# Row maxima from packed three-product strips, in a two-layer attention and mixture-of-experts kernel

## Chip, cores and metric

One core of one Trainium2 chip runs the whole program. The metric is the device time of one launch in microseconds (us); less is better. Engines are called TensorE (PE in the rows), VectorE (DVE), ScalarE (ACT), GpSimd (POOL) and SyncE (SP, which issues most transfers).

## What is computed

The input x is 16 batches of 512 tokens of 128 values. Four blocks follow one another, each `x = x + block(layernorm(x))`: attention with a relative position bias, a top-2 mixture of 8 experts, attention without bias, and the same mixture again. Attention, with 16 heads of 8 values:

```python
q, k, v = heads(x @ Wq + bq), heads(x @ Wk + bk), heads(x @ Wv + bv)
scores = einsum('bhqd,bhkd->bhqk', q * scale, k)      # + 8 * rel_bias[bucket(k - q)] in the first
out = einsum('bhqk,bhkd->bqhd', softmax(scores, axis=-1), v).reshape(B, S, 128) @ Wo + bo
```

The mixture blocks aren't touched by the change.

## The kernel before

`attention_phase` runs twice (names that begin with aa_ for the first, ab_ for the second). It works on one batch per step, in a software pipeline of four stages. In step s the stage "front" is at batch s+2, "A" at s+1, "B" at s and "tail" at s-1. A step has 16 slots, one per head, and each engine has its own program over the slots. Steps -2 to 0 and 13 to 16 are written out; steps 1 to 12 are a loop of six passes over two steps, with a branch back after each pass. So step 14 has no front, and step 15 has neither front nor A.

- **front**: the layernorm's last part (`normalize`, L641, VectorE, slot 0), four transposes (xT), projections q, k and v on TensorE into the one PSUM bank `spare`. ScalarE reads q and k and splits each, with GpSimd (`rests` L604, `last_part` L609), into three bf16 parts (q_high L538, q_mid L543 and so on). SyncE stores the parts to DRAM (L409) and reloads them as `q_stack` and `k_stack` (L385, L388), 72 rows per head that hold all nine products of parts. The stacks are double-buffered, one pair per batch in flight, and loaded in two halves of eight heads.
- **A**: the row maxima. Per slot, four matmuls of 96 rows x 512 columns (L510) fill the four banks of `a_ps`, and VectorE takes two of them at a time with `reduce_max` (L750). In slots 2 and 9 TensorE transposes half of the maxima (max_hi, max_lo); VectorE negates and splits them in four operations (L655, L659, L663, L666), and SyncE stores them as three more rows of the stack (L394). B of slot 0 and of slot 8 waits for that.
- **B**: the scores again, now transposed and with the maxima subtracted: four matmuls per slot of 99 rows x 512 columns (L518) into the two banks of `b_ps`, each followed by an exponential on ScalarE (L589) into `probs`. Tile c may start when the exponential of tile c-2 is done. In the first attention GpSimd then multiplies the head's probabilities by a bias table (`band`, L625 and L627).
- **the value products** (L494) run a quad of heads behind: eight fp32 instructions per slot, four heads side by side at output partitions 0, 32, 64 and 96. In slots 1 to 3 of each four they stand between the second and third matmul of B, in slots 0, 4, 8 and 12 behind the fourth, and there the first of a quad waits for the quad's last exponential (or band).
- **tail**: the sums of each quad are copied by ScalarE (`keep_heads`, L573, slots 0, 4, 8, 12), transposed (heads0 to heads3), divided by the row sum, transposed (outT), projected (y) and added to x.

`SPARE_USES` gives the order of TensorE's uses of `spare` at the ends of slots, `SCALAR_SIDE` and `VECTOR_SIDE` those of side work as (slot, tile or pair, what, stage). SyncE's program is one in-order chain of waits and issues per step.

Of the kernel before, what the change touches and what calls it, by code (L numbers as in the profile page):

```python
# [6 lines left out]
BF16 = mybir.dt.bfloat16  # L7
I32 = mybir.dt.int32
ALU = mybir.AluOpType
# [7 lines left out]
GROUPS, GROUP = 4, 4  # L17
EXPERTS, FFN_DIM = 8, 512
# [7 lines left out]
A_ROWS = MAX_ROW  # L26
B_ROWS = MAX_ROW + PARTS
BAND = P + MAX_DISTANCE
# [15 lines left out]
V_COLS = HEAD_DIM + 1  # L44

# [111 lines left out]
class Norm:  # L157
# [53 lines left out]
VECTOR_SIDE = [  # L211
# [9 lines left out]
LAST_PART_SLOTS = {6: 0, 8: 1}  # L221
# [22 lines left out]
def attention_phase(nc, sems, tag, x_sb, mv_all, rstd, ident, w_dram, rel_bias):  # L244
# [4 lines left out]
    with ExitStack() as ctx:  # L249
# [9 lines left out]
        bv_rows = sb("bv_rows", [P, EMBD])  # L259
        bo_rows = sb("bo_rows", [P, EMBD])  # L260
        x_norm = sb("x_norm", [P, TILES, EMBD])
        x_normT = sb("x_normT", [P, SEQ])
        proj = sb("proj", [P, SEQ])
        rest = sb("rest", [P, SEQ])
        parts = [sb("q_parts", [P, PARTS, SEQ], BF16), sb("k_parts", [P, PARTS, SEQ], BF16)]
        v_stage = sb("v_stage", [P, TILES, HEADS, V_COLS])
        v_aug = [sb(f"v_aug{i}", [P, TILES, HEADS, V_COLS]) for i in range(2)]
# [22 lines left out]
        if biased:  # L290
            setup_bias(nc, sems, tag, probs, heads_outT, heads_raw, q_stack, k_stack, band, rel_bias, spare)
# [1280 lines left out]
```

## Time and profile before

| | us |
|---|---|
| median of three runs (3063.66 to 3067.19) | 3066.04 |
| span of the profiled execution | 3065.2 |
| first attention, steps of the loop | 56.1 and 61 to 65 in turn |
| second attention, steps of the loop | 54.4 and 59 to 60 in turn |
| the two mixtures, roughly | 500 and 465 |

The profile is of one execution, and 3065.2 us from its first to its last instruction is the only time of its own that it has; it is 0.8 us under the median. A row of the chronological view gives start, duration, engine, line and operation, how many neighbouring instructions of the same kind are merged (x), and in brackets how long the engine had stood idle and what released it. The duration of a matmul is from its start to its modelled end, and matmuls overlap, so the distance between starts is what one costs. The view by stretches gives the busy time of each engine in a window, and the granted TensorE clock as a share of 2.4 GHz.

### The profile page before, as it was taken

The page shows a single profiled execution, that of the slowest core. Times are in us where ns is not written, and L with a number is a line of the kernel's source. Part 1 is how long each engine was busy: PE and PEld are TensorE (multiplying, and loading weights), DVE is VectorE, ACT ScalarE, POOL GpSimd, SP SyncE. Part 2 cuts the span into 40 slices and gives each one's busy share as a digit, 9 for nine tenths or more (in the row PEclk, how much of TensorE's full clock was granted, in tenths as well). Part 3 has the DMA queues.
Part 4 walks back from the last instruction along what each step waited for, and adds up shares of the span by engine and source line. Part 5 has one row for each costly group of instructions (what it writes and reads, how often), then busy time and mean ns, then how long its engine had stood idle before and what let it go on. Part 6 is the DMA issues. An engine that isn't in the chain of part 4 may idle for free. (4 is left out here: it accounts for less than half of the span.)

```text
span 3065.2 us, 56977 instructions
## 1 busy us (share of the span) xinstructions
PE 2544.0 (83%) x15144; PEld 1266.7 (41%) x15145; DVE 1969.0 (64%) x3815; ACT 1729.2 (56%) x3979; POOL 1144.2 (37%) x1180
## 2 busy tenths in 40 slices
PE   1499999999999865899806999999999997499983
PEld 0123223323333254888701333333333324488872
DVE  3588788888798453233376887787788864432244
ACT  0167667667677623565502767777667774165651
POOL 2156556556555527470751100100001000665246
PEclk9899999999999967999956999999999997599996
DMA  7221111221121022231313121221221202133234
GB/s 188 74 58 61 51 58 47 63 58 47 54 57 53 2 74 81 88 110 57 100 35 83 56 63 51 61 60 48 65 58 49 63 17 62 56 103 96 76 85 116
DMA packets 251546, 205.59 MB, mean 67 GB/s; under 512 B 45200, under 2 KB 230640, under 8 KB 251376
## 3 DMA queue, kind: packets, MB, share of 16 engines
q1 hardware_dynamic: 235008, 170.35, 19.8%
q0 software_dynamic: 16384, 33.59, 3.5%
q14 instruction: 106, 0.87, 0.1%
q8 instruction: 48, 0.79, 0.1%
HBM read 128.23 MB, written 73.62 MB: 66 GB/s over the span
## 5 line engine op out<-in xcount | busy, mean ns | idle before, releaser
L750 DVE TENSOR_REDUCE ab_row_max<-ab_a_ps 128x2 f32<-128x1024 f32 x512 | 619.6, 1218 | 170.8 <-PE ab_a_ps L510 165.9
L589 ACT ACTIVATE aa_probs<-aa_b_ps 128x512 f32<-128x512 f32 x1024 | 558.2, 598 | 301.5 <-PE aa_b_ps L518 298.6
L750 DVE TENSOR_REDUCE aa_row_max<-aa_a_ps 128x2 f32<-128x1024 f32 x512 | 616.5, 1214 | 135.8 <-PE aa_a_ps L510 115.1
L589 ACT ACTIVATE ab_probs<-ab_b_ps 128x512 f32<-128x512 f32 x1024 | 557.9, 598 | 258.3 <-PE ab_b_ps L518 255.4
L625 POOL TENSOR_TENSOR aa_probs<-aa_probs,aa_band 128x576 f32<-128x576 f32 x256 | 360.3, 1407 | 404.8 <-ACT aa_probs L589 404.6
L1293 ACT ACTIVATE f_hiddenT<-f_up_ps,f_small_cols 128x128 f32<-128x128 f32 x1192 | 340.9, 368 | 226.5 <-PE f_down_ps L1248 214.1
L510 PE MATMUL aa_a_ps<-aa_k_stack,aa_q_stack 96*128 96x512 bf16 x1024 | 403.9, 401 | 54.0 <-DVE aa_row_max L750 39.0
L518 PE MATMUL ab_b_ps<-ab_q_stack,ab_k_stack 99*128 99x512 bf16 x1024 | 394.6, 388 | 32.9 <-ACT ab_probs L589 28.6
L510 PE MATMUL ab_a_ps<-ab_k_stack,ab_q_stack 96*128 96x512 bf16 x1024 | 399.6, 397 | 23.9 <-DMA ab_q_stack<-ab_parts_q 14.3
L518 PE MATMUL aa_b_ps<-aa_q_stack,aa_k_stack 99*128 99x512 bf16 x1024 | 396.7, 390 | 17.6 <-ACT aa_probs L589 13.4
L1239 PE MATMUL f_up_ps<-f_xsT,f_w_now 128*128 128x128 f32 x2384 | 339.2, 287 | 25.3 <-DVE f_w_now L1439 22.9
L1168 POOL DMA_INDIRECT f_row_space<-results_dram,f_slot_of x256 | 245.9, 961 | 301.3 <-DMA results_dram<-f_ys 224.8
L1239 PEld LDWEIGHTS f_up_ps<-f_xsT,f_w_now 128*128 128x128 f32 x2384 | 301.0, 198 | 43.9 <-issue 28.6
L1248 PE MATMUL f_down_ps<-f_w,f_hiddenT 128*128 x2384 | 315.2, 276 | 3.6 <-ACT f_hiddenT L1293 3.6
L1150 POOL DMA_INDIRECT sorted_dram<-f_row_space,f_slot_of x256 | 251.4, 982 | 147.5 <-issue 77.4
L1248 PEld LDWEIGHTS f_down_ps<-f_w,f_hiddenT 128*128 128x128 f32 x2384 | 290.2, 192 | 4.7 <-issue 4.7
L1445 DVE TENSOR_TENSOR f_ys<-f_down_ps,f_b_rows 128x128 f32<-128x128 f32 x298 | 86.3, 290 | 311.1 <-PE f_down_ps L1248 310.5
L494 PE MATMUL aa_o_ps<-aa_probs,aa_v_aug 128*9 128x512 f32 x2048 | 275.5, 612 | 6.4 <-POOL aa_probs L627 4.1
L494 PE MATMUL ab_o_ps<-ab_probs,ab_v_aug 128*9 128x512 f32 x2048 | 273.6, 608 | 1.5 <-ACT ab_heads_raw L573 1.5
L1439 DVE COPY f_w_now<-f_w 128x512 f32 x298 | 133.2, 449 | 196.2 <-issue 98.3
L604 POOL TENSOR_TENSOR ab_rest<-ab_proj,ab_q_parts 128x512 f32<-128x512 f32 x16 | 18.5, 1157 | 632.5 <-ACT ab_q_parts L538 632.5
L510 PEld LDWEIGHTS aa_a_ps<-aa_k_stack,aa_q_stack 96*128 96x128 bf16 x1024 | 100.1, 100 | 322.8 <-issue 143.1
(235 smaller groups left out, 2450.3 us busy)
## 6 DMA issues: line engine op xcount, KB each, us to landing
f_xs<-sorted_dram SPq DMA_DIRECT2D x298, 64.0 KB
results_dram<-f_ys SPq DMA_DIRECT2D x298, 64.0 KB
aa_k_stack<-aa_parts_k SPq DMA_DIRECT2D x96, 192.0 KB
aa_q_stack<-aa_parts_q SPq DMA_DIRECT2D x288, 64.0 KB
ab_k_stack<-ab_parts_k SPq DMA_DIRECT2D x96, 192.0 KB
ab_q_stack<-ab_parts_q SPq DMA_DIRECT2D x288, 64.0 KB
f_w<-in_L_ffn_w SPq DMA_DIRECT2D x32, 256.0 KB, 6.1
aa_parts_q<-aa_q_parts SPq DMA_DIRECT2D x16, 384.0 KB, 2.3
```

What stands on the lines that cost most here:

```text
L494: last = nc.tensor.matmul(o_ps[32 * j:32 * j + V_COLS, :], v_aug[which][:, c, h, :], probs[:, h % (2 * GROUP), c, :], start=(c == 0), stop ...
L510: last = nc.tensor.matmul(a_ps[:, c, :], q_stack[1 - par][0:A_ROWS, slot, c * P:(c + 1) * P], k_stack[1 - par][0:A_ROWS, slot, :], start=T ...
L518: nc.tensor.matmul(b_ps[:, c % 2, :], k_stack[par][0:B_ROWS, slot, c * P:(c + 1) * P], q_stack[par][0:B_ROWS, slot, :], start=True, stop=T ...
L589: nc.scalar.activation(probs[:, slot % (2 * GROUP), c, :], b_ps[:, c % 2, :], ACT.Exp).then_inc(exp_done, 1)
L625: nc.gpsimd.tensor_tensor(first, first, table, ALU.mult)
L750: nc.vector.reduce_max(row_max[:, TILES * slot + 2 * i:TILES * slot + 2 * i + 2], a_ps[:, 2 * i:2 * i + 2, :], AX.X).then_inc(max_taken, 1)
L1150: nc.gpsimd.indirect_dma_start(out=xs_dram[c % 2], in_=x_norm[:, CHUNK_START[c] + t, :], in_offset=None, out_offset=bass.IndirectOffsetOnA ...
L1168: nc.gpsimd.indirect_dma_start(out=result(c, i, t), out_offset=None, in_=ys_dram[c % 2], in_offset=bass.IndirectOffsetOnAxis(ap=slots(c, i ...
L1239: last = nc.tensor.matmul(up_ps[:, parity, span], w1_now[:, parity, span], xsT[:, parity, :], start=True, stop=True)
L1248: last = nc.tensor.matmul(down_ps[:, parity, 0:EMBD], hiddenT[:, parity, f * P:(f + 1) * P], w2_sb[:, bass.ds(e, 1), f, :].rearrange("p o ...
L1293: last = nc.scalar.activation(hiddenT[:, parity, span], up_ps[:, parity, span], ACT.Relu, bias=b1_cols[:, bass.ds(e, 1), f])
L1439: nc.vector.tensor_copy(w1_now[:, parity, :], w1_sb[:, bass.ds(e, 1), :].rearrange("p o n -> p (o n)")).then_inc(w1_ready, 1)
```

## The change

- A no longer multiplies stack rows. Four heads lie in row strips of 32 partitions (`q_strip`, `k_strip`): 24 rows, or 28 with the bias, that hold three of the nine products of parts (high x high, high x mid, mid x high). Slot 4g + c does query tile c of the heads 4g to 4g+3: four matmuls at start partitions 0, 32, 64, 96, one per bank of `a_ps`, issued together between the second matmul of B and the value products (`maxima_scores`). There are as many matmuls and reductions as before. The maximum is then of approximated scores, and a softmax doesn't depend on what is subtracted.
- `q_stack` and `k_stack` are single-buffered; half 1 is loaded in the slots 0 to 8 of the step that uses it, half 0 in the second half of the step before. SyncE's chain per step is in a new order. The parts are stored in more copies, so that each load of a stack is one transfer instead of three; the strips are stored and loaded besides.
- Two quads accumulate in one pass of `o_ps`, in 18 columns per head (`v_pairs`), so heads are summed eight at a time: `keep_heads`, the transposes and the division run twice per batch, not four times. The bias of v is folded into bo once; v goes from `spare` into `v_pairs` by ScalarE (slot 8, tile 2) and no longer over VectorE.
- `normalize` (two operations on a 128 x 512 tile), the addition of bo and the splitting of the maxima (`split_max`, four operations on 32 x 128, in slots 3 and 11, ahead of that slot's band) move to GpSimd; VectorE only negates and copies the maxima out of `spare`, behind its reductions of slot 3 and 10.
- `spare` has ten uses per step instead of twelve, and side work has other slots.

```diff
 SPARE_USES = [
-    (1, "xT", "front"), (2, "max_hi", "B"), (3, "q", "front"), (4, "heads2", "tail"), (5, "k", "front"),
-    (6, "heads3", "tail"), (7, "v", "front"), (8, "outT", "tail"), (9, "max_lo", "A"), (10, "y", "tail"),
-    (12, "heads0", "B"), (14, "heads1", "B"),
+    (1, "xT", "front"), (2, "max_hi", "B"), (3, "q", "front"), (5, "k", "front"), (6, "heads1", "tail"),
+    (7, "v", "A"), (8, "outT", "tail"), (9, "max_lo", "A"), (10, "y", "tail"), (13, "heads0", "B"),
 ]
 SCALAR_SIDE = [
-    (2, 1, "xT", "front"), (4, 1, "q", "front"), (4, 3, "q_high", "front"), (5, 3, "q_mid", "front"),
-    (6, 1, "k", "front"), (6, 3, "k_high", "front"), (8, 1, "k_mid", "front"), (9, 1, "outT", "tail"),
+    (2, 0, "xT", "front"), (4, 0, "q", "front"), (4, 2, "q_high", "front"), (5, 2, "q_mid", "front"),
+    (6, 0, "k", "front"), (6, 2, "k_high", "front"), (8, 0, "k_mid", "front"), (8, 2, "v", "A"),
+    (9, 0, "outT", "tail"),
 ]
 VECTOR_SIDE = [
-    (0, 0, "normalize", "front"), (2, 1, "max_hi.0", "B"), (3, 0, "max_hi.1", "B"), (3, 1, "max_hi.2", "B"),
-    (4, 0, "max_hi.3", "B"), (4, 1, "heads2.0", "tail"), (5, 0, "heads2.1", "tail"), (6, 0, "v_aug", "A"),
-    (6, 1, "heads3.0", "tail"), (7, 0, "heads3.1", "tail"), (7, 1, "v", "front"), (9, 1, "max_lo.0", "A"),
-    (10, 0, "max_lo.1", "A"), (10, 1, "max_lo.2", "A"), (11, 0, "max_lo.3", "A"), (11, 1, "y.0", "tail"),
-    (12, 0, "y.1", "tail"), (12, 1, "heads0.0", "B"), (13, 0, "heads0.1", "B"), (13, 1, "y.2", "tail"),
-    (14, 0, "y.3", "tail"), (14, 1, "heads1.0", "B"), (15, 0, "heads1.1", "B"), (15, 1, "y.4", "tail"),
+    (3, "max_hi", "B"), (7, "heads1", "tail"), (10, "max_lo", "A"), (11, "y.0", "tail"), (12, "y.1", "tail"),
+    (13, "y.2", "tail"), (14, "heads0", "B"),
...
-LAST_PART_SLOTS = {6: 0, 8: 1}
+LAST_PART_SLOTS = {6: 0, 9: 1}
...
+                def load_strips(which):
+                    for j in range(GROUP):
+                        rows = slice(STRIP * j, STRIP * j + STRIP_ROWS)
+                        for strip, drams in ((q_strip, strip_dram[0]), (k_strip, strip_dram[1])):
+                            src = drams[which].rearrange("(g j d) t n -> j (d t) g n", j=GROUP, d=HEAD_DIM)
+                            sp.dma_start(strip[which][rows, :, :], src[j]).then_inc(strip_loaded, 16)
...
+                def store_parts(which):
+                    q_parts, q_terms = parts[0], strip_dram[0][which]
+                    for j in range(PARTS):
+                        dst = q_dram[which].rearrange("i e j n -> e i j n")[:, :, j, :]
+                        sp.dma_start(dst, q_parts[:]).then_inc(parts_stored, 16)
+                    twice = [P, 2, SEQ]
+                    sp.dma_start(q_terms[:, 0:2, :], q_parts[:, 0:1, :].broadcast_to(twice)).then_inc(parts_stored, 16)
+                    sp.dma_start(q_terms[:, 2:3, :], q_parts[:, 1:2, :]).then_inc(parts_stored, 16)
+                def store_k_parts(which):
+                    k_parts, k_terms = parts[1], strip_dram[1][which]
+                    twice = [P, 2, SEQ]
+                    sp.dma_start(k_dram[which], k_parts[:]).then_inc(parts_stored, 16)
+                    sp.dma_start(k_terms[:, 0:3:2, :], k_parts[:, 0:1, :].broadcast_to(twice)).then_inc(parts_stored, 16)
+                    sp.dma_start(k_terms[:, 1:2, :], k_parts[:, 1:2, :]).then_inc(parts_stored, 16)
...
                 def step(st, par, on):
+                    if on("B"):
+                        wait(sp, b_full, st.at(lambda s: HEADS * TILES * s))
+                        load_stacks(par, 1)
+                        store_max(1, st.at(lambda s: 8 * s + 8))
+                        wait_apart(sp, stack_loaded[1], st.at(lambda s: 16 * per_half * (s + 1)), passed)
                     if on("A"):
-                        wait(sp, b_full, st.at(lambda s: HEADS * TILES * s))
-                        load_stacks(1 - par, 1)
-                    if on("B"):
-                        store_max(par, 1, st.at(lambda s: 6 * s + 6))
+                        wait(sp, b_full, st.at(lambda s: HEADS * TILES * s + half * TILES))
+                        load_stacks(1 - par, 0)
+                    if on("front"):
+                        sp.wait_ge(parts_ready, st.at(lambda s: 2 * (s + 2) + 1))
+                        store_parts(par)
+                        sp.wait_ge(parts_ready, st.at(lambda s: 2 * (s + 2) + 2))
+                        store_k_parts(par)
+                        wait_apart(sp, parts_stored, st.at(lambda s: 16 * per_store * (s + 3)), passed)
+                        wait(sp, a_full, st.at(lambda s: PAIRS * (s + 1)))
+                        load_strips(par)
...
+                        h = GROUP * quad + j
+                        first = h * PAIR_COLS + (V_COLS if member == 0 else 0)
+                        last = nc.tensor.matmul(o_ps[32 * j:32 * j + PAIR_COLS, :],
+                                                v_pairs[which][:, c, first:first + PAIR_COLS],
                                                 probs[:, h % (2 * GROUP), c, :],
-                                                start=(c == 0), stop=(c == TILES - 1))
+                                                start=(c == 0 and member == 0),
+                                                stop=(c == TILES - 1 and member == 1))
...
+                def maxima_scores(st, par, slot):
+                    g, c = slot // TILES, slot % TILES
+                    for j in range(GROUP):
+                        if j % 2 == 0:
+                            wait(pe, max_taken, st.at(lambda s: PAIRS * (s + 1) + 2 * slot + j // 2 - 1))
+                        rows = slice(STRIP * j, STRIP * j + strip_rows)
+                        last = nc.tensor.matmul(a_ps[:, j, :], q_strip[1 - par][rows, g, c * P:(c + 1) * P],
+                                                k_strip[1 - par][rows, g, :], start=True, stop=True)
+                        if j % 2 == 1:
+                            last.then_inc(a_full, 1)
...
-                            if on("A"):
-                                if c % 2 == 0:
-                                    wait(pe, max_taken, st.at(lambda s: PAIRS * (s + 1) + 2 * slot + c // 2 - 1))
-                                last = nc.tensor.matmul(a_ps[:, c, :],
-                                                        q_stack[1 - par][0:A_ROWS, slot, c * P:(c + 1) * P],
-                                                        k_stack[1 - par][0:A_ROWS, slot, :], start=True, stop=True)
-                                if c % 2 == 1:
-                                    last.then_inc(a_full, 1)
                             if on("B"):
                                 wait(pe, exp_done, st.at(lambda s: HEADS * TILES * s + TILES * slot + c - 1))
                                 nc.tensor.matmul(b_ps[:, c % 2, :],
-                                                 k_stack[par][0:B_ROWS, slot, c * P:(c + 1) * P],
-                                                 q_stack[par][0:B_ROWS, slot, :],
+                                                 k_stack[0:B_ROWS, slot, c * P:(c + 1) * P],
+                                                 q_stack[0:B_ROWS, slot, :],
                                                  start=True, stop=True).then_inc(b_full, 1)
+                            if c == 1 and on("A"):
+                                maxima_scores(st, par, slot)
...
+                    elif what == "v":
+                        wait(act, pv_done, st.at(lambda s: HEADS * s))
+                        act.wait_ge(spare_full, st.at(spare_index(what)))
+                        v = v_pairs[1 - par][:].rearrange("p t (h c) -> p (t h) c", c=PAIR_COLS)
+                        nc.scalar.copy(v[:, :, V_COLS:V_COLS + HEAD_DIM],
+                                       spare[:].rearrange("p (n d) -> p n d", d=HEAD_DIM)).then_inc(spare_free, 1)
...
+                        if slot == GROUP and on("tail"):
+                            keep_heads(st, 1)
+                        if slot == 3 * GROUP and on("B"):
+                            keep_heads(st, 0)
...
+                        if on("front") and slot == 0:
+                            normalize(st)
+                        if on("front") and slot == 10:
+                            add_bias(st)
+                        if on("B") and slot == 3:
+                            split_max(st, 1)
+                        if on("A") and slot == 11:
+                            split_max(st, 0)
```

## Rows read from the trace of the kernel before

**Rows 1.** The page's first part: engine, busy us, share, instructions.

```profile
PE 2544.0 (83%) x15144; PEld 1266.7 (41%) x15145; DVE 1969.0 (64%) x3815; ACT 1729.2 (56%) x3979; POOL 1144.2 (37%) x1180
```

**Rows 2.** Stretches of one step: us, busy of five engines (x instructions), clock, DMA share, GB/s.

```profile
599.70:655.80 56.10, 54.05 (x306) 18.12 (x302) 50.02 (x69) 40.27 (x78) 33.59 (x37) 1.00 0.20 57
655.80:716.80 61.00, 56.66 (x306) 18.60 (x302) 49.02 (x69) 40.44 (x77) 33.53 (x37) 0.94 0.18 53
1758.70:1813.10 54.40, 53.77 (x306) 18.07 (x302) 45.27 (x69) 40.21 (x77) 4.64 (x4) 1.00 0.21 59
1813.10:1872.80 59.70, 55.50 (x308) 18.22 (x302) 45.60 (x69) 40.65 (x78) 4.64 (x4) 0.97 0.19 55
2489.60:2541.70 52.10, 46.48 (x252) 13.15 (x248) 21.60 (x41) 36.82 (x70) 0.00 (x0) 0.97 0.01 2
```

**Rows 3.** TensorE in order of time, a slot of an ordinary step (first attention).

```profile
556.78 0.38 PE L510 MATMUL aa_a_ps<-aa_k_stack,aa_q_stack 96*128 96x512 bf16 x1
557.00 0.38 PE L518 MATMUL aa_b_ps<-aa_q_stack,aa_k_stack 99*128 99x512 bf16 x1
557.30 1.04 PE L494 MATMUL aa_o_ps<-aa_probs,aa_v_aug 128*9 128x512 f32 x8
558.28 0.39 PE L510 MATMUL aa_a_ps<-aa_k_stack,aa_q_stack 96*128 96x512 bf16 x1
```

**Rows 4.** TensorE in order of time, step 15 of the second attention, without A.

```profile
2511.41 0.79 PE L518 MATMUL ab_b_ps<-ab_q_stack,ab_k_stack 99*128 99x512 bf16 x2 [0.34 <-ACT ab_probs L589]
...
2514.58 0.60 PE L518 MATMUL ab_b_ps<-ab_q_stack,ab_k_stack 99*128 99x512 bf16 x2
...
2517.17 0.88 PE L518 MATMUL ab_b_ps<-ab_q_stack,ab_k_stack 99*128 99x512 bf16 x2 [0.47 <-ACT ab_probs L589]
2517.98 1.05 PE L494 MATMUL ab_o_ps<-ab_probs,ab_v_aug 128*9 128x512 f32 x8
2518.96 0.60 PE L518 MATMUL ab_b_ps<-ab_q_stack,ab_k_stack 99*128 99x512 bf16 x2
...
2520.04 0.88 PE L518 MATMUL ab_b_ps<-ab_q_stack,ab_k_stack 99*128 99x512 bf16 x2 [0.36 <-ACT ab_probs L589]
...
2526.16 0.66 PE L432 MATMUL ab_spare<-ident,ab_heads_raw 128*128 128x128 f32 x4
2526.65 0.60 PE L518 MATMUL ab_b_ps<-ab_q_stack,ab_k_stack 99*128 99x512 bf16 x2
...
2535.05 0.79 PE L518 MATMUL ab_b_ps<-ab_q_stack,ab_k_stack 99*128 99x512 bf16 x2 [0.56 <-ACT ab_probs L589]
...
2537.46 1.90 PE L494 MATMUL ab_o_ps<-ab_probs,ab_v_aug 128*9 128x512 f32 x8
```

**Rows 5.** ScalarE in order of time, the same step.

```profile
2519.39 2.23 ACT L589 ACTIVATE ab_probs<-ab_b_ps 128x512 f32<-128x512 f32 x4 [0.64 <-PE ab_b_ps L518]
```

**Rows 6.** Groups by line: count | busy us, mean ns | idle before, releaser.

```profile
L750 DVE TENSOR_REDUCE ab_row_max<-ab_a_ps 128x2 f32<-128x1024 f32 x512 | 619.6, 1218 | 170.8 <-PE ab_a_ps L510 165.9 <-DVE mv_all L727 2.9
L625 POOL TENSOR_TENSOR aa_probs<-aa_probs,aa_band 128x576 f32<-128x576 f32 x256 | 360.3, 1407 | 404.8 <-ACT aa_probs L589 404.6
L627 POOL TENSOR_TENSOR aa_probs<-aa_probs,aa_band 128x128 f32<-128x128 f32 x256 | 117.0, 457 | 0.0
L604 POOL TENSOR_TENSOR ab_rest<-ab_proj,ab_k_parts 128x512 f32<-128x512 f32 x16 | 18.6, 1161 | 37.7 <-ACT ab_k_parts L538 37.7
L554 ACT ACTIVATE ab_proj<-ab_spare,ab_qk_bias 128x512 f32<-128x512 f32 x32 | 22.1, 691 | 8.2 <-PE ab_spare L458 8.2
```

**Rows 7.** VectorE in order of time, at a branch back of the first attention.

```profile
565.16 1.22 DVE L750 TENSOR_REDUCE aa_row_max<-aa_a_ps 128x2 f32<-128x1024 f32 x1 [3.64 <-issue]
```

**Rows 8.** SyncE in order of time; then transfers by issue: KB each, us to landing.

```profile
1834.68 0.30 SPq L385 DMA_DIRECT2D ab_k_stack<-ab_parts_k  x1
...
sorted_dram<-zeros SPq DMA_DIRECT2D x1, 4544.0 KB, 27.9
out<-x_sb SPq DMA_DIRECT2D x1, 2048.0 KB, 9.1
```

More of the change, by code:

```diff
@@ L44 @@
 V_COLS = HEAD_DIM + 1
+PAIR_COLS = 2 * V_COLS
 class Step:
@@ L377, in load_stacks @@
                 def load_stacks(which, h):
+                    heads = slice(h * half, (h + 1) * half)
+                    k_rows = k_dram[which].rearrange("(h d) j n -> (d j) h n", d=HEAD_DIM)
                     for i in range(PARTS):
[L380 to L383 removed]
@@ L384, in load_stacks @@
-                        q_rows = parts_dram[0].rearrange("(h d) j n -> d j h n", d=HEAD_DIM)
-                        sp.dma_start(k_stack[which][rows, heads, :], k_rows[:, heads, :]).then_inc(stack_loaded[h], 16)
-                        for j in range(PARTS):
-                            dst = q_stack[which][row + j:row + j + PARTS * (HEAD_DIM - 1) + 1:PARTS, heads, :]
-                            sp.dma_start(dst, q_rows[:, i, heads, :]).then_inc(stack_loaded[h], 16)
-                def store_max(which, h, count):
+                        rows = slice(i * PARTS * HEAD_DIM, (i + 1) * PARTS * HEAD_DIM)
@@ L478, in value_products @@
                 def value_products(st, par, on, slot):
-                    g, c = slot // GROUP - 1, slot % GROUP
-                    if not (on("B") if g >= 0 else on("tail")):
+                    quad, c = slot // GROUP - 1, slot % GROUP
+                    if not (on("B") if quad >= 0 else on("tail")):
                         return
-                    g, lag, which = (g, 0, par) if g >= 0 else (GROUPS - 1, 1, 1 - par)
+                    quad, lag, which = (quad, 0, par) if quad >= 0 else (GROUPS - 1, 1, 1 - par)
@@ new lines, in read_max, with finish_heads @@
+                    wait(dve, max_chain, st.at(lambda s: 8 * batch(s) + 4 * h))
+                    dve.wait_ge(spare_full, st.at(spare_index(what)))
+                    nc.vector.tensor_scalar(max_negated[:], spare[0:half * TILES, 0:P], -1.0, None,
+                                            ALU.mult).then_inc(spare_free, 1)
+                    dve.wait_ge(spare_free, st.at(spare_index(what)))
+                    dve.sem_inc(max_read, 1)
+                def finish_heads(st, what):
+                    g = int(what[-1])
+                    rows = spare[:].rearrange("p (t j r) -> p t j r", t=TILES, j=GROUP)
+                    if g == 0:
+                        wait(dve, spare_full, st.at(lambda s: spare_index("outT")(s)))
+                    dve.wait_ge(spare_full, st.at(spare_index(what)))
+                    nc.vector.reciprocal(recip[:], rows[:, :, :, HEAD_DIM:PAIR_COLS:V_COLS]).then_inc(recip_ready, 1)
+                    dve.wait_ge(recip_ready, st.at(lambda s: SUMS * (s - g) + g + 1))
+                    for member in range(2):
+                        first = HEAD_DIM * GROUP * (2 * g + member)
+                        out = heads_out[:, :, first:first + 32].rearrange("p t (j d) -> p t j d", d=HEAD_DIM)
+                        last = nc.vector.tensor_tensor(
+                            out, rows[:, :, :, V_COLS * member:V_COLS * member + HEAD_DIM],
+                            recip[:, :, :, member:member + 1].broadcast_to([P, TILES, GROUP, HEAD_DIM]), ALU.mult)
+                    last.then_inc(spare_free, 1)
@@ new lines, in _ @@
+                firsts = const_dram.rearrange("(g j) r q -> j r g q", j=GROUP)
+                for which in range(2):
+                    for j in range(GROUP):
+                        rows = slice(STRIP * j + STRIP_ROWS, STRIP * j + STRIP_ROWS + TILES)
+                        sp.dma_start(q_strip[which][rows, :, :], firsts[j, 0:TILES]).then_inc(rows_loaded, 16)
+                        sp.dma_start(k_strip[which][rows, :, :],
+                                     every.broadcast_to([TILES, GROUPS, SEQ])).then_inc(rows_loaded, 16)
```

310 lines of the change are left out of this document (145 added, 165 removed).

## Prediction

> **What bounds the kernel now.** The page's first part comes first: TensorE is busy for 83% of the span, VectorE for 64%, ScalarE for 56% [rows 1]. That is a mean over two attentions and two mixtures, and only the attentions change, so the view by stretches is next. An ordinary step of the second attention takes 54.4 us with TensorE busy for 53.8, one of the first 56.1 with 54.1; every other step is longer by the branch back, 59.7 and 61.0 in the stretches shown [rows 2]. TensorE is the bound there, and the chronological view says how a slot is spent: eight bf16 matmuls 0.22 us apart, 0.31 from the last of them to the value products, 0.98 for those [rows 3]: 8 x 0.22 + 0.09 + 0.98 = 2.83, and 45.3 for 16 slots, with the uses of the spare bank on top.
>
> It is tempting to take A's 64 matmuls x 0.22 = 14 us and call three quarters of it, 10.6 us a step, the gain. The trace holds a counterexample: step 15, which has no A at all. Its slots 0 to 7 take 2535.05 - 2511.41 = 23.64 us, 47.3 for sixteen, and TensorE stands idle in every slot for ScalarE [rows 4]. A plain slot there is 2.87 us from 2517.17 to 2520.04: 0.50 between the first two B matmuls (0.88 for the pair less 0.38 for one), 0.31 to the value products, 0.98 for them, 1.08 from B's third matmul to the next slot's first [rows 3, 4]. The last is no work: `b_ps` has two banks, so the next slot's first matmul waits for the third's exponential and its second for the fourth's. ScalarE needs 2.23 us for four exponentials and then waits 0.64 for a matmul that stands behind the value products [rows 5]. So the cycle is third B matmul, exponentials, second B matmul, value products, third B matmul; neither engine is full, yet nothing in it can go earlier. The changed kernel puts A into exactly this cycle, between the second B matmul and the value products.
>
> **The change, step by step (second attention).** Start from the 47.3.
> - Summing eight heads at a time: two fewer ScalarE copies ahead of slots 0 and 8. The slot with a copy takes 3.17 (2511.41 to 2514.58) [rows 4]; without, the second and third exponential limit it to about 2.89, so 0.3 each, -0.6. Two transposes of sums leave slots 4 and 12, where they cost 0.49 each (2526.16 to 2526.65) [rows 4]: -1.0. outT in slot 8 still costs 0.5, and the first half that I doubled doesn't have it: +0.5. That makes 46.2. Uses of up to 0.9 us in other slots are covered by the wait of 1.08 and the one behind it.
> - The front's work on ScalarE was covered by TensorE and no longer is. A slot-middle piece (tile 2) stands between the third and fourth exponential, on the cycle: q_mid and k_high about 0.6 each. In slots 4 and 8, where the value products stand last, q with q_high and k_mid with v delay the fourth B matmul or the next slot's second: about 0.9 and 0.7, with 0.69 for one piece [rows 6]. Pieces at tile 0 of other slots are covered. +2.8.
> - A itself, 12 slots (in the four quad-first slots it stands in front of a matmul that waits for ScalarE until 1.1 us anyway). The trace has no row strips. The nearest row is the value products, four side by side at output partitions: a pass of two fp32 instructions would be four times 0.22, 0.86, and takes 0.98 [rows 3]. So a packed group costs its stream plus 0.12, here 0.22 + 0.12 = 0.34. The bounds: 0.31 if the strips overlap as well and only the change of packing of 0.09 is added, 0.53 if only the pairs that share a signal overlap (0.44 + 0.09), 0.97 if nothing does (0.88 + 0.09). I take 0.34, as it is the same kind of packing: 12 x 0.34 = 4.1. VectorE's reductions are as before, 2 x 1.22 a slot [rows 6], and their side work fits beside a slot of 3.2; only slot 1, after a short slot, has A's second pair wait 0.2.
>
> The Trainium skill (TensorE: Matmul & The Clock Gate, Part 3, packing small matmuls) states a 3.07-fold speed for four row tiles of 32 rows and 512 columns; an estimate by that page is 0.88 / 3.07 = 0.29 for the four, 0.38 with the 0.09, and a total 14 us higher. No run here shows it yet.
>
> Sum: 46.2 + 2.8 + 4.1 + 0.2 = 53.3 against 54.4: -1.1 a step, x 14 = -15. Steps 14 and 15 together: about -3.
>
> **First attention.** The same cycle, plus GpSimd. Its band takes 1.41 + 0.46 a head [rows 6], and the value products of a quad wait for it. The splitting of max_hi now stands ahead of slot 3's band. It can't start before VectorE has done slot 3's reductions and read the maxima, 3.8 us into slot 3 or 0.7 into slot 4; four operations, each at most the 0.46 of the smallest band form [rows 6] plus 0.1 for its wait, end at about 2.6; the band ends at 4.5, where the value products would start at 3.0: +1.5. The same in slot 12, which starts its wait later: +0.7. In slot 0, where nothing else delays, +0.5. And after a gap of that size the clock may fall: in step 15 the value products at 2537.46 take 1.90 instead of 1.05, behind a stretch of waits [rows 4], which costs about 1.5 (0.9 on them, the rest on what follows). I count one such fall per step. 53.1 + 1.5 + 0.7 + 0.5 + 1.5 = 57.3 against 56.1: +1.2, x 14 = +17; steps 14 and 15 -1.
>
> **The rest.** At a branch back VectorE stands idle for 3.64 us [rows 7]; before, it came to it last, behind a blocked copy, and the first attention lost about 7 us a pass where the second lost 5. The new order moves that copy to slot 13: -1.7 x 6 = -10. The tails lose one round of copy, transposes and division: -1.5 each, -3. Setting up: one zero fill of stacks less, one more chain for v's bias, GpSimd's `normalize` (2 x 1.16 [rows 6]) instead of VectorE's 1.1: -2. In total -15 - 3 + 17 - 1 - 10 - 3 - 2 = -17, from the profile's 3065.2 (the median of the runs is 0.8 higher): 3049 us as a median.
>
> **SyncE's chain** I cost at nothing, with little to spare. Half 0 of the next stack is requested after slot 7 (27 us), then come 2.3 MB of stores instead of 0.8, a wait for all of them, eight strip loads, and only behind these the store of the maxima that slot 0 of the next step (53) needs. Transfers alone ran at 163 GB/s (4544 KB in 27.9 us) and 225 (2048 KB in 9.1) [rows 8]. 3.5 MB take 15 to 21 us, so the stores are down at 42 to 48; eight issues of up to 0.47 and three of 0.61 (the rates of before, a third of it lower at 0.30 [rows 8]) and 1.9 for landing put the maxima at 50 to 56.
>
> **Rivals.**
> 1. Cheap strips and a GpSimd that keeps up: A hardly lengthens the cycle (0.22), and the first attention has neither the stall of slot 4 nor a fall of the clock. 52 and 53.5 a step give -34 and -36, total about 2978. For it: value products start all four at once. Against: the position of `split_max`.
> 2. Strips overlap in pairs or not at all. Each 0.1 us costs 12 x 0.1 x 30 steps = 36 us: 0.53 gives 3117, 0.97 gives 3276. It ends slower as soon as A takes more than 0.39. For it: rows show output columns packed, never rows.
> 3. The clock falls in the second attention too, for TensorE now waits in every slot; once a step, as twice in step 15, +1.5 x 14 = 3070, twice 3091. Against: A fills part of the waits that step 15 has bare.
> 4. SyncE's chain is late: at the slow rate slot 0 waits 2.5 us in each of 28 steps: 3119. It decides from 53 us on.
>
> **How the numbers follow.** Forecast 0.35 (its own range 3025 to 3075), rival 1 0.17, rival 2 0.17, rival 3 0.14, rival 4 0.17. Within 0.2% is 3060 to 3072, about what a measurement of this kernel can tell from no change. Faster takes 0.28 of the forecast's and all of rival 1's, 0.45; same 0.04 and 0.05 of rival 3, 0.09; slower 0.46. The range reaches from 2980 to 3140: it holds rivals 3 and 4, the pairs of rival 2 and most of rival 1; matmuls that don't overlap at all stay out.
>
> **What the profile after would show.** Distance from B's second matmul to the value products 0.65 in plain slots if A takes 0.34; a plain slot of 3.2; ordinary steps of 53 and 57. TensorE's busy share down, VectorE's idle up, with no engine above 90% in a step. For rival 2 starts of the four A matmuls 0.1 or 0.2 apart; for 3 value products of 1.9 in the middle of a step; for 4 TensorE idle in slot 0 until a transfer of maxima; for the first attention TensorE idle on the band in slot 4. I am wrong at the root if a plain slot without A's cost comes out under 2.87.

## The result, and the profile after

The changed kernel takes 3097.93 us (median of 4 runs, 3093.89 to 3102.62) against 3066.61 of the kernel before beside it: ratio 1.0089, 95% interval 1.0064 to 1.0113. It is slower by 31 us, where I forecast 17 us faster. None of the rivals that ended slower had the cause found here.

The first part of the page after, against [rows 1] (columns as there), and the instruction queue of part 3, after and then before:

```profile
PE 2346.9 (76%) x14892; PEld 1128.6 (36%) x14893; DVE 1774.6 (57%) x3240; ACT 1715.7 (55%) x3947; POOL 1317.2 (43%) x1535
...
q14 instruction: 57, 0.47, 0.1%
...
q14 instruction: 106, 0.87, 0.1%
```

Then the stretches that answer to [rows 2], one ordinary step of each attention (columns: us, busy us of PE, PEld, DVE, ACT, POOL, granted clock, DMA share, GB/s):

```profile
2062.23:2119.44 57.21, 47.34 (x302) 13.50 (x302) 41.30 (x50) 39.94 (x76) 10.73 (x15) 1.00 0.36 85
662.10:720.40 58.30, 47.49 (x298) 13.38 (x301) 42.07 (x50) 39.90 (x76) 39.39 (x48) 1.00 0.40 95
```

TensorE's work in a step fell from 53.8 to 47.3 us, and yet the step grew from 54.4 to 57.2, at full clock, with no engine above 83%. So the question is what TensorE waits for. The view of waits, TensorE in that step of the second attention (line, releaser: us in total, times, longest):

```profile
PE ab_b_ps L580 <- ACT ab_probs L658: 4.7, 10, 0.7
PE ab_spare L508 <- DVE ab_heads_out L773: 1.7, 1, 1.7
PE ab_spare L527 <- DVE ab_max_negated L754: 1.1, 1, 1.1
PE ab_spare L512 <- DVE ab_max_negated L754: 1.1, 1, 1.1
```

The first line is the cycle with ScalarE that I had reckoned with. The other three are new: TensorE waits for the bank `spare`. In order of time, TensorE in an ordinary slot (2078.19 on) and in slot 10 (2064.24 on):

```profile
2064.24 0.88 PE L580 MATMUL ab_b_ps<-ab_q_stack,ab_k_stack 99*128 99x512 bf16 x2 [0.36 <-ACT ab_probs L658]
2065.05 0.39 PE L564 MATMUL ab_a_ps<-ab_k_strip,ab_q_strip 24*128 24x512 bf16 x4
2065.38 1.05 PE L550 MATMUL ab_o_ps<-ab_probs,ab_v_pairs 128*18 128x512 f32 x8
2066.36 0.60 PE L580 MATMUL ab_b_ps<-ab_q_stack,ab_k_stack 99*128 99x512 bf16 x2
2068.08 1.16 PE L527 MATMUL ab_spare<-ab_w,ab_heads_outT 128*128 128x128 f32 x8 [1.11 <-DVE ab_max_negated L754]
2069.07 0.60 PE L580 MATMUL ab_b_ps<-ab_q_stack,ab_k_stack 99*128 99x512 bf16 x2
...
2078.19 0.88 PE L580 MATMUL ab_b_ps<-ab_q_stack,ab_k_stack 99*128 99x512 bf16 x2
2079.00 0.39 PE L564 MATMUL ab_a_ps<-ab_k_strip,ab_q_strip 24*128 24x512 bf16 x4
2079.32 1.05 PE L550 MATMUL ab_o_ps<-ab_probs,ab_v_pairs 128*18 128x512 f32 x8
2080.31 0.60 PE L580 MATMUL ab_b_ps<-ab_q_stack,ab_k_stack 99*128 99x512 bf16 x2
2081.39 0.88 PE L580 MATMUL ab_b_ps<-ab_q_stack,ab_k_stack 99*128 99x512 bf16 x2 [0.47 <-ACT ab_probs L658]
```

The ordinary slot is 3.20 us (2081.39 - 2078.19) and A's four matmuls take 0.32 of it (2079.32 - 2079.00); 3.2 and 0.34 were forecast. Slot 10 takes 4.83 (2069.07 - 2064.24). VectorE in the same stretch, and in slot 7:

```profile
2065.48 2.36 DVE L816 TENSOR_REDUCE ab_row_max<-ab_a_ps 128x2 f32<-128x1024 f32 x2 [0.84 <-PE ab_a_ps L564]
2067.76 0.27 DVE L754 TENSOR_SCALAR ab_max_negated<-ab_spare 32x128 f32<-32x128 f32 x1
...
2110.47 2.36 DVE L816 TENSOR_REDUCE ab_row_max<-ab_a_ps 128x2 f32<-128x1024 f32 x2 [1.36 <-PE ab_a_ps L564]
2112.74 0.35 DVE L768 RECIPROCAL ab_recip<-ab_spare 128x32 f32<-128x32 f32 x1
2113.12 0.49 DVE L773 TENSOR_TENSOR ab_heads_out<-ab_spare,ab_recip 128x128 f32<-128x128 f32 x2
```

The maxima were transposed into the bank at 2063.60. VectorE, done with the reductions of slot 9, stands idle for 0.84 us before those of slot 10 start at 2065.48, but its program has the read behind both of them, 2.36 us long. The next use of the bank, y, is due at the end of the same slot, so it waits. In the kernel before, the first of the two operations that read the bank followed the reductions of the slot of its own use, and the second, which frees the bank, stood behind the first reduction of the next slot (`max_lo.0` at (9, 1), `max_lo.1` at (10, 0)). TensorE waits for the bank nowhere in its step of 54.4 us from 1758.70. In the changed kernel slot 3 repeats the wait with q (1.11) and slot 7 with v (1.71): 3.9 us of waits.

### The profile page after: what moved, and what is told of

Read it like the earlier page. It is cut to its first block and busy times, and to the rows that moved or that the text cites. A ratio compares the mean times of both kernels' runs of the same rounds, so it can differ in the third digit from the quotient of the medians.

```text
span 3097.6 us, 56217 instructions
## 1 busy us (share of the span) xinstructions
PE 2346.9 (76%) x14892; PEld 1128.6 (36%) x14893; DVE 1774.6 (57%) x3240; ACT 1715.7 (55%) x3947; POOL 1317.2 (43%) x1535
## 5 line engine op out<-in xcount | busy, mean ns | idle before, releaser
L816 DVE TENSOR_REDUCE aa_row_max<-aa_a_ps 128x2 f32<-128x1024 f32 x512 | 602.0, 1220 | 282.5 <-PE aa_a_ps L564 281.8
L816 DVE TENSOR_REDUCE ab_row_max<-ab_a_ps 128x2 f32<-128x1024 f32 x512 | 602.1, 1220 | 278.4 <-PE ab_a_ps L564 276.1
L580 PE MATMUL ab_b_ps<-ab_q_stack,ab_k_stack 99*128 99x512 bf16 x1024 | 358.6, 399 | 92.8 <-ACT ab_probs L658 74.4
L580 PE MATMUL aa_b_ps<-aa_q_stack,aa_k_stack 99*128 99x512 bf16 x1024 | 355.9, 396 | 95.4 <-ACT aa_probs L658 76.7
L550 PE MATMUL aa_o_ps<-aa_probs,aa_v_pairs 128*18 128x512 f32 x2048 | 280.1, 621 | 17.4 <-POOL aa_probs L740 15.9
L550 PE MATMUL ab_o_ps<-ab_probs,ab_v_pairs 128*18 128x512 f32 x2048 | 278.8, 618 | 1.0 <-ACT ab_probs L658 1.0
L580 PEld LDWEIGHTS ab_b_ps<-ab_q_stack,ab_k_stack 99*128 99x128 bf16 x1024 | 83.5, 98 | 456.5 <-ACT ab_probs L658 436.3
L580 PEld LDWEIGHTS aa_b_ps<-aa_q_stack,aa_k_stack 99*128 99x128 bf16 x1024 | 81.7, 97 | 457.8 <-ACT aa_probs L658 433.6
L694 POOL CAST ab_max_parts<-ab_max_negated 32x128 bf16<-32x128 f32 x32 | 8.9, 279 | 541.0 <-DVEq L758 483.9
L1357 ACT COPY f_xsT<-f_xT_ps 128x128 f32<-128x128 f32 x298 | 82.6, 277 | 157.5 <-PE f_xT_ps L1302 109.9
```

Source lines behind the costliest of these rows:

```text
L550: last = nc.tensor.matmul(o_ps[32 * j:32 * j + PAIR_COLS, :], v_pairs[which][:, c, first:first + PAIR_COLS], probs[:, h % (2 * GROUP), c, ...
L580: nc.tensor.matmul(b_ps[:, c % 2, :], k_stack[0:B_ROWS, slot, c * P:(c + 1) * P], q_stack[0:B_ROWS, slot, :], start=True, stop=True).then_ ...
L816: nc.vector.reduce_max(by_head[:, GROUP * g + 2 * i:GROUP * g + 2 * i + 2, c], a_ps[:, 2 * i:2 * i + 2, :], AX.X).then_inc(max_taken, 1)
```

## Experiments

The kernel before took 3067.9 to 3074.8 us (median) beside these runs, which are of three chips, so the ratios are what compares. A step is that of the second attention, then of the first.

**Moving the reads.** One edit to VectorE's program of the changed kernel:

```diff
+READ_FIRST = ("max_hi", "max_lo", "heads1")
 ...
                     for slot in range(SLOTS):
+                        for at, what, stage in VECTOR_SIDE:
+                            if at == slot and on(stage) and what in READ_FIRST:
+                                side(st, what)
                         for i in range(2):
                             if on("A"):
 ...
```

> The changed kernel, but VectorE reads max_hi, max_lo and heads1 out of the spare bank ahead of the two reductions of slots 3, 10 and 7 instead of behind them. Theory T1 (TensorE's three waits for the bank, 3.9 to 4.8 us a step, are the whole miss): the waits of 1.1, 1.1 and 1.7 us on spare end, ordinary steps of the second attention 53.3 us, of the first 54 to 55, total 2985 (2970 to 3005). Rival R1 (ScalarE would have held these slots anyway, the waits are cover): at most 0.5 us a step comes back, total 3083 to 3098. Rival R2 (the time went into the transfers or the clock): no change, 3098.

Measured: 2959.72 us, ratio 0.9622 (0.9594 to 0.965). Steps 52.7 and 54.0. The stretches of one step each, then TensorE's waits in the first of them, which are for ScalarE alone:

```profile
2077.12:2129.80 52.68, 46.65 (x301) 13.75 (x302) 41.32 (x50) 39.86 (x77) 10.73 (x15) 1.00 0.44 105
352.27:406.28 54.01, 46.80 (x302) 13.76 (x302) 42.08 (x50) 39.98 (x76) 39.38 (x48) 1.00 0.43 103
```

```profile
PE ab_b_ps L582 <- ACT ab_probs L660: 5.0, 11, 0.7
```

The mechanism of T1 holds: the three waits are gone, and three reads that stood behind 2.4 us of reductions are the difference between 0.9% slower and 3.8% faster. The total lies 10 us under T1's range of 2970 to 3005. Each step had lost 4.5 us, more than the waits of 3.9.

With `READ_FIRST = ("max_hi", "max_lo")`:

> As the kernel with all three reads moved, but only the reads of the maxima (slots 3 and 10); heads1 stays behind its slot's reductions. T1 with additive prices (1.3 us each for the maxima, 1.7 to 2.1 for heads1): steps shorter by 2.6, total about 3020 (3010 to 3035). If the three waits share one cause and only moving all of them helps: 3080 or more.

Measured: 3032.35 us, 0.986 (0.9834 to 0.9886); step 54.7. So the two reads of maxima are worth 2.5 us a step, near their waits of 2.2, and heads1 the other 2.0, near its 1.7: each wait has its own price, and moving only some of the reads helps too.

**The converse, in the kernel before.** Its `VECTOR_SIDE` with max_hi.0 and .1 at (3, 1), max_lo.0 and .1 at (10, 1), heads3.0 and .1 at (7, 1), so that the bank comes free one reduction (1.2 us) later:

> The kernel before, with one thing of the changed one: the reads of max_hi, max_lo and heads3 stand behind both reductions of the slot after the use (slots 3, 10, 7), instead of between a slot's reductions. T1: TensorE gets three waits of about 1 us a step here too, and as it is full in this kernel all of it shows: steps of 57 to 58 us in the second attention, total 3150 (3110 to 3180). Rival (the waits cost only because TensorE's slot is otherwise empty): within 10 us of the kernel before.

Measured: 3268.01 us, 1.0626 (1.0585 to 1.0666); steps 60.1 and 61.7 to 64.7. TensorE, then VectorE, in slot 10:

```profile
2133.00 1.16 PE L474 MATMUL ab_spare<-ab_w,ab_heads_outT 128*128 128x128 f32 x8 [1.60 <-DVE ab_max_rest L659]
...
2131.22 1.23 DVE L750 TENSOR_REDUCE ab_row_max<-ab_a_ps 128x2 f32<-128x1024 f32 x1 [0.72 <-PE ab_a_ps L510]
2132.36 0.27 DVE L655 TENSOR_SCALAR ab_max_parts<-ab_spare 32x128 bf16<-32x128 f32 x1
2132.67 0.28 DVE L659 SCALAR_TENSOR_TENSOR ab_max_rest<-ab_spare,ab_max_parts 32x128 f32<-32x128 f32 x1
```

The same order makes the same three waits, here 1.6 us each. The direction was right, the size low: I had put them at about 1, and the total at 3110 to 3180. A step grew by 5.6 us, again more than its waits.

**Where A stands.** The changed kernel with A behind the fourth B matmul:

```diff
-                            if c == 1 and on("A"):
+                            if c == TILES - 1 and on("A"):
```

> The changed kernel with A's four matmuls issued behind the slot's fourth B matmul instead of its second; the reads stay behind the reductions. My cycle argument (second B matmul, A, value products, third B matmul are on the chain; TensorE waits about 1 us behind the fourth): 12 slots x 0.33 = 4.0 us a step come back, unless the waits on spare grow by as much, for A's reductions now end later in the slot, and so does the read behind them. With the reads where they are I expect the waits to grow: total 3000 to 3090. If A's place does not matter (rival): 3098 +- 6. If the later reductions cost more than A's place gives: above 3098.

> Both edits: the three reads ahead of the reductions, and A behind the fourth B matmul. Cycle argument: 53.3 - 4.0 = 49.3 us for a step of the second attention, 50 to 52 for the first (its band on GpSimd then shows in slots 0, 4 and 12), total 2870 (2845 to 2910). If A's position does not matter: as the kernel with the reads alone, 2985.

Measured: with the reads behind the reductions 3360.7 us, 1.0937 (1.0907 to 1.0967), steps of 68.2; with the reads first 2962.4 us, 0.9626 (0.9592 to 0.9659), the same as without moving A. The first shows how a late read grows. TensorE in slot 10:

```profile
2251.24 0.40 PE L564 MATMUL ab_a_ps<-ab_k_strip,ab_q_strip 24*128 24x512 bf16 x4
2254.26 2.08 PE L527 MATMUL ab_spare<-ab_w,ab_heads_outT 128*128 128x128 f32 x8 [2.63 <-DVE ab_max_negated L754]
2256.13 1.06 PE L580 MATMUL ab_b_ps<-ab_q_stack,ab_k_stack 99*128 99x512 bf16 x2
2257.12 1.91 PE L550 MATMUL ab_o_ps<-ab_probs,ab_v_pairs 128*18 128x512 f32 x8
```

A chain of A, two reductions, read and y now stands bare: 2.63, 2.39 and 3.23 us in the three slots, and behind each the clock falls (value products of 1.91 instead of 1.05). I had left out the falls, so the range of 3000 to 3090 was missed by 270 us.

The second missed its forecast too (2870, steps of 49.3; the ordinary steps are 52.8), and it corrects my view of the cover. TensorE in that kernel, from value products to value products over the slot of y (2128.89 to 2132.50), and over a slot with a short use (2138.71 to 2141.58):

```profile
2128.89 1.05 PE L552 MATMUL ab_o_ps<-ab_probs,ab_v_pairs 128*18 128x512 f32 x8
...
2132.50 1.05 PE L552 MATMUL ab_o_ps<-ab_probs,ab_v_pairs 128*18 128x512 f32 x8
...
2138.71 1.05 PE L552 MATMUL ab_o_ps<-ab_probs,ab_v_pairs 128*18 128x512 f32 x8
...
2141.58 1.05 PE L552 MATMUL ab_o_ps<-ab_probs,ab_v_pairs 128*18 128x512 f32 x8
```

And the slot of y with A early, in the kernel with the reads first:

```profile
2132.94 1.05 PE L552 MATMUL ab_o_ps<-ab_probs,ab_v_pairs 128*18 128x512 f32 x8
...
2134.37 1.06 PE L529 MATMUL ab_spare<-ab_w,ab_heads_outT 128*128 128x128 f32 x8
...
2136.14 1.05 PE L552 MATMUL ab_o_ps<-ab_probs,ab_v_pairs 128*18 128x512 f32 x8
```

A slot with a short use or none drops to 2.87 (2141.58 - 2138.71), A's 0.33 saved as the cycle argument says; but the slot of y takes 3.61 instead of 3.20, since A has used up the wait that hid y. The wait covers one of them. Over a whole step the two orders come out alike, 52.75 us late against 52.68 early: the slots of y, q and v lose 0.4, 0.6 and 0.8, slot 0 with its neighbours 0.5, and the others win it back. Two of these don't fit the reading that long uses alone decide. The slot of k, a long use, gains 0.3 (3.39 for 3.71), and around slot 0, where no long use stands, A's second pair waits 0.32 for VectorE. I drew from y all the same that A should move only where no long use follows:

```diff
+LATE_A = (1, 2, 6, 9, 11, 13, 14, 15)
-                            if c == 1 and on("A"):
+                            if c == (TILES - 1 if slot in LATE_A else 1) and on("A"):
```

> The kernel with the three reads ahead of the reductions, and A's matmuls behind the fourth B matmul in eight slots only (1, 2, 6, 9, 11, 13, 14, 15: no long use of the spare bank behind them, and not the first of a quad); in the others A stays behind the second. Theory T2: the wait of 1.08 us at the end of a slot covers either A or a use of the spare bank, not both, so A moved there gains 0.33 in slots without a long use and nothing in those with one (why moving all of them gave nothing). Steps of 50.4 us in the second attention (52.7 - 0.33 x 5 - 0.2 x 3), about 51.8 in the first, total 2893 (2880 to 2915). Rival: A's place does not matter at all, 2960; or VectorE, whose reductions then start later, becomes the bound: 2940 to 2970.

Measured: 3180.36 us, 1.0341 (1.0309 to 1.0373), steps of 61.4. Missed by 290 us. Slot 9 into slot 10, TensorE, then the stretch of that step and one of its waits:

```profile
2121.11 0.40 PE L568 MATMUL ab_a_ps<-ab_k_strip,ab_q_strip 24*128 24x512 bf16 x4
...
2122.82 0.39 PE L568 MATMUL ab_a_ps<-ab_k_strip,ab_q_strip 24*128 24x512 bf16 x2 [0.57 <-DVE ab_row_max L823]
2123.96 0.61 PE L568 MATMUL ab_a_ps<-ab_k_strip,ab_q_strip 24*128 24x512 bf16 x2 [0.74 <-DVE ab_row_max L823]
2124.49 1.91 PE L554 MATMUL ab_o_ps<-ab_probs,ab_v_pairs 128*18 128x512 f32 x8
```

```profile
2119.65:2181.09 61.44, 52.32 (x298) 14.88 (x294) 40.98 (x50) 39.88 (x76) 10.75 (x15) 0.92 0.38 90
```

```profile
PE ab_a_ps L568 <- DVE ab_row_max L823: 5.6, 9, 0.7
```

A late A followed by an early one leaves 1.7 us between them (2121.11 to 2122.82 even with the wait), where VectorE needs 2.36 for the first one's reductions. Five places of a step have this order, with nine waits for VectorE, 5.6 us in all; they are on the cycle, and the clock falls behind some (0.92 over the step, value products of 1.91). The step grew by 8.7. VectorE is busy for two thirds of a step, but it needs A's work evenly spaced.

**Loop code.** The kernel with the reads first, and four increments of a semaphore that nobody waits for in each of VectorE's slots:

```diff
+                        for k in range(4):
+                            dve.sem_inc(padding, 1)
```

> The kernel with the three reads ahead of the reductions, with 64 semaphore increments (nobody waits for them) added to each of VectorE's steps: its loop body grows from 208 instructions to 336, that of the kernel before has 278. Theory T3: the stall at the branch back is the reload of loop code (the instruction queues carry 31 and 32 packets of one kind in the two loops of the kernel before, 7 and 7 in the changed one) and comes back with the longer body: some 3.6 us of VectorE with no releaser at each pass and a fall of TensorE's clock behind some, 4 to 6 us x 12 passes, total 3010 (2995 to 3035). Rival: the stall had another cause (a blocked copy at the end of VectorE's step, as the prediction had it), total 2960 to 2970.

Measured: 2970.97 us, 0.967 (0.9638 to 0.9702). T3's total of 3010 (2995 to 3035) is missed, and the rival's 2960 to 2970 is nearer; but in the second attention the stall that T3 names does come back. Packets of the instruction queue in 690 us of the second attention (packets, MB, share): the kernel before, the changed one, the one with the longer loop:

```profile
q14 instruction: 29, 0.24, 0.2%
```

```profile
q14 instruction: 6, 0.05, 0.0%
```

```profile
q14 instruction: 32, 0.26, 0.2%
```

There the long loop is, by its packets, fetched again and VectorE stalls with no releaser (five times, 12.1 us in all); the longer steps take 54.1 to 57.0 us instead of 52.7 to 54.2. In 700 us of the first attention the same body stays at 9 packets, without a stall, so its length alone doesn't decide. What decides stays open. The Trainium skill (Runtime: NRT & Kernel Launch, Instruction fetch mechanics) says that a taken branch to code outside the two pages held has to fetch the page first; that packets and stalls come together here agrees with it.

**The blocked copy at the end of the step**, which the prediction named. In the kernel before:

```diff
-    (14, 0, "y.3", "tail"), (14, 1, "heads1.0", "B"), (15, 0, "heads1.1", "B"), (15, 1, "y.4", "tail"),
+    (14, 0, "y.3", "tail"), (14, 1, "heads1.0", "B"), (15, 0, "heads1.1", "B"), (15, 0, "y.4", "tail"),
```

> The kernel before, with the last copy of the statistics (y.4) moved from the end of slot 15 to between its two reductions. The prediction's theory of the branch back (VectorE comes to it last, behind that blocked copy): 1.7 us less at each of six passes of the first attention and as much in the second, 10 to 20 us off, 3046 to 3056. T3 (code is loaded anew whatever stands last): no change, 3060 to 3072.

Measured: 3041.66 us, 0.9896 (0.9856 to 0.9937), 31 us faster, more than either theory gave, and in the first attention alone, where both attentions were forecast to gain: its two steps of a pass fall from 56.1 and 61 to 65 to 54.8 and 57 to 62, those of the second stay at 54.5 and 59 to 60. In 700 us of the first attention VectorE's idle time with no releaser falls from 30.0 us in ten places to 13.5 in seven, and TensorE's wait for VectorE from 30.4 to 14.6, with the same 31 packets: by the packets, code is still fetched, and less waits for it. So the copy counts where VectorE comes last, as I read it. Not all of the gain is the branch back's, since the step without one is 1.3 us shorter as well. In the second attention ScalarE is the one that stalls there. ScalarE of the kernel before at a branch back:

```profile
1838.81 0.59 ACT L573 COPY ab_heads_raw<-ab_o_ps 128x512 f32<-128x512 f32 x1 [3.47 <-issue]
```

TensorE then waits 3.81 us and runs the next value products in 1.90. In the changed kernel neither stall is left.

**ScalarE's pieces.** The kernel with the reads first, with q_high at (5, 0), q_mid (7, 0), v (8, 0), k_mid (10, 0), `REST_SLOTS = {5: 0, 8: 1}`, `LAST_PART_SLOTS = {7: 0, 10: 1}`, and the bias on x in GpSimd's slot 14:

> The kernel with the three reads ahead of the reductions, and ScalarE's front pieces moved off the places that the prediction priced: q_high from slot 4's third tile to slot 5's first, q_mid from slot 5's third to slot 7's first, v from slot 8's third to its first, k_mid from slot 8 to slot 10 (GpSimd's two last parts and the bias on x follow). By the prediction's prices (about 0.6 for a piece between the third and fourth exponential, 0.7 in a slot where the value products stand last) the step gets 1.5 us shorter: 51.2 in the second attention, total 2915 (2905 to 2935). Rival: the pieces were covered anyway, 2960 +- 5; or SyncE, which gets k's parts 3 us later, now holds slot 0 of the next step (its stores of the maxima land about 6 us before it now): 2960 or more.

Measured: 2957.98 us, 0.9643 (0.9616 to 0.9669): no gain, where 2915 was forecast. Steps 52.2 (-0.5; every second one is 53.7) and 54.6 (+0.6). In the second attention the moves gave a third of what I had priced, in the first they cost.

The same with A late:

> As the kernel with ScalarE's pieces moved, and all of A behind the fourth B matmul. If the gain of the moved pieces is the same with A at the end: as that kernel, 2915 (2900 to 2940). If it is not there, because the end of a slot has then no cover left for a piece either: 2940 to 2970.

Measured: 3009.23 us, 0.9822 (0.9789 to 0.9855), steps 54.6 and 56.4. Missed: with A late the moved pieces cost 1.8 us a step in the second attention and 3.5 in the first, instead of bringing 1.5. That they and A use the same wait is how I read it; no run takes the two apart.

**Traffic.** The kernel with the reads first, and a second copy of q's stores:

```diff
                         sp.dma_start(dst, q_parts[:]).then_inc(parts_stored, 16)
+                        dst = q_again[which].rearrange("i e j n -> e i j n")[:, :, j, :]
+                        sp.dma_start(dst, q_parts[:]).then_inc(parts_stored, 16)
```

> The kernel with the three reads ahead of the reductions, with the stores of q's parts issued twice (the second time into a scratch array that nobody reads): 1.2 MB more a step, waited for by SyncE like the others. It prices the prediction's rival 4. The maxima are stored some 6 us ahead of slot 0 of the next step in the kernel without this; three more issues of 0.6 us and 1.2 MB at about 200 GB/s, 6 us, take that away: 2960 to 3000. If traffic by itself slowed the cycle, without SyncE being late: plain slots longer than 3.20 and a total above 3000.

Measured: 2971.38 us, 0.9681 (0.9653 to 0.9709); steps 52.7 to 54.4, of which slot 0 now and then waits for the maxima:

```profile
2160.11 0.60 PE L585 MATMUL ab_b_ps<-ab_q_stack,ab_k_stack 99*128 99x512 bf16 x2 [0.78 <-DMA ab_q_stack<-ab_max_parts]
```

1.2 MB more a step reach the edge of SyncE's slack (seven such waits in 690 us, 5.5 us in all) and don't slow the cycle: a plain slot stays at 3.20. As forecast.

## Why the prediction was wrong

- **The step that failed** is the sentence "Uses of up to 0.9 us in other slots are covered by the wait of 1.08 and the one behind it". It looked at TensorE's time for a use and not at when the bank comes free. The cover itself is real: with the reads moved, the slot of y takes 3.20, as a plain slot does. The diff says it plainly: `VECTOR_SIDE` loses its pair index, so every read now stands behind both reductions of the slot after its use, and three uses follow one slot later. I had written of the whole of VectorE that "their side work fits beside a slot of 3.2", which is true of its busy time and says nothing of its order. I even had that order in hand: the first attention's sum times `split_max` by "It can't start before VectorE has done slot 3's reductions and read the maxima", but didn't ask who else waits for that read. Price: 4.5 us a step, 138 us in all (3097.93 - 2959.72; 143 by the two ratios).
- **The size of the miss is luck in part.** The forecast is 49 us low, less than the late reads cost. Without them the kernel takes 2960, 89 under the forecast: some 46 us too little was credited to the branch back, and 46 (3.3 a step) and 8 too much put on the ordinary steps of the two attentions, while falls of the clock in single steps take about 13 back.
- **The cycle argument** held for the plain slots: plain slot 3.20 forecast, 3.20 measured; A 0.34 forecast, 0.32 to 0.33 measured; step without the three waits 53.3 forecast, 52.7 measured. The counterexample of step 15 was the right one to start from. The estimate of 0.38 by the Trainium skill (TensorE: Matmul & The Clock Gate, Part 3) was a little high here. Rival 2 falls: the four start together, as their row of x4 lasts 0.39 us, no longer than one B matmul. What the argument didn't carry is the guess built on it later, that A at the end of a slot is free: 49.3 forecast, 52.8 measured.
- **The step's other terms** were less sure. ScalarE's pieces at +2.8 look too high: moving those priced at 1.5 gave 0.5; no run prices the rest.
- **First attention**: 57.3 forecast, 58.3 measured, close by chance. The terms of GpSimd and the clock, 4.2 over the 53.1 of the cycle, were too large (without the late reads 54.0 against 52.7, 1.3), and the 4.3 us of late reads were missing. TensorE waits for the band 0.4 in slots 0 and 4 and never in slot 12; the clock of an ordinary step is 1.00, so the fall that I counted in every step comes only in some (steps of up to 60.1). The sum also starts from 53.1 where the step above it came to 53.3. The wait in slot 4 is short as `split_max` takes 1.7 us and starts right behind the read:

```profile
PE aa_o_ps L550 <- POOL aa_probs L740: 0.8, 2, 0.4
...
698.34 0.28 POOL L694 CAST aa_max_parts<-aa_max_negated 32x128 bf16<-32x128 f32 x1 [1.68 <-DVEq L758]
```

- **The branch back** was the second large miss, on the other side. I took 1.7 x 6 = 10 us, for the first attention alone. In the kernel before a pass costs a mean of 6.4 us extra in the first attention and 4.8 in the second; in the changed one no extra goes with a pass (every third step or so is 2 us longer, with a clock below 1). Over the five passes seen that is 56 us. I had named only VectorE's stall and its copy; that copy alone was worth 31 us, and in the second attention the stall was ScalarE's.
- **Rival 4** falls: SyncE has issued the stores of the maxima by 2073.0, they land at most 3.5 us behind their issue, and the first B matmul of slot 0, which needs them, starts at 2084.59, so at least 8 us are left. Rival 3 doesn't decide either: the extra steps with a lower clock cost 2 us in one step of three, not 1.5 in each. Rival 1 had A at 0.22 and no wait for the band, and is off the result by 120; its steps of 52 and 53.5 are near the 52.7 and 54.0 that the kernel takes once the reads are moved.
- **The sum.** By the time of each phase's outT copies, the changed kernel is 4.2 us later at the first, 7.6 longer over the first attention, 0.6 between, 21.8 over the second and 1.8 shorter behind: 32.4, from 3065.2 to 3097.6.

## What to carry to other kernels

For each shared buffer write down, on the reader's engine, what stands ahead of the read in program order: the producer's next use waits for that, however idle the reader is on average. A wait that hides work is only so long; list what already stands in it before moving another thing there. Work that one engine hands to another in a fixed cycle has to stay evenly spaced: bunched, it cost 8.7 us a step here, with the receiver busy for two thirds of it.

## What the runs showed of the hardware

- Four matmuls of 24 rows x 512 bf16 columns at four row offsets start together and occupy 0.32 us, change of packing before the value products included; those of 96 rows started 0.22 us apart, 0.88 for four [rows 3].
- TensorE's clock fell behind each of the three waits of 2.4 to 3.2 us with A late (value products of 1.91 us), and the step grew by 11 us where the waits themselves grew by 4.4. Behind waits of 1.1 to 1.7 the step of 57.2 us shown above stays at 1.00. In the step ahead of it, with the same waits, the clock fell behind the 1.71 (0.94 over 2004.00 to 2062.20), and behind the pair of 0.57 and 0.74 in the kernel with A moved by slot it fell too. So the length of one wait doesn't tell it. TensorE of the changed kernel in that step:

```profile
2054.12 1.57 PE L508 MATMUL ab_spare<-ab_w,ab_x_normT 128*128 128x128 f32 x8 [1.71 <-DVE ab_heads_out L773]
...
2058.35 1.91 PE L550 MATMUL ab_o_ps<-ab_probs,ab_v_pairs 128*18 128x512 f32 x8
```

- Whether a loop's code is fetched again shows, as I read it, in the instruction queue: 29 to 32 packets against 6 to 9 in some 700 us, and stalls with no releaser only beside the many. A body of 336 instructions was fetched again in one place of the program and not in another.
